# Layer-norm statistics, clearing, the own-chunk exchange and weight loads moved between the stages of an eight-core hybrid layer

### Which function is being tuned?

```python
# x: 2 x 2048 x 256, 16 heads of 16
x = x + attn_a(layernorm(x), wq, wk, wv, wo, head_dirs, scale)
x = x + ffn(layernorm(x), router_w, router_b, expert_w, expert_b)
x = x + attn_b(layernorm(x), w_qkv, b_qkv, w_out, b_out)
x = x + ffn(layernorm(x), router_w, router_b, expert_w, expert_b)
# attn_a: causal softmax of q3.k3*scale + (q3.dir)(k3.dir), q3 and k3 3 wide per head
# attn_b: scores (1 + arccos(cos(q,k)))**-3.2, scaled by row and column sums, then by the row
# ffn: softmax router over 8 experts, the top one's product times its probability
```

### Which lines change?

The load stage and the first root stage are gone: the projections of A load the rows and take statistics, root and reciprocal chunk by chunk. Their stores start with each part instead of with all three. GpSimd clears A's stacks in that stage (whole ones, 128 partitions). The exchange that puts the own chunk first is done at the end of attention A, on the rows X in step 14, on the outputs VO of 15 heads in step 15, and on the last head's at the end. The output weights of A are loaded in A's projections, those of projection B during the first feed-forward part.

```diff
-        def load_stage():
...
+        def project_a_stage(buffers, wo):
...
+                        load_rows(0)
+                        sp.dma_start(identf[:], io["ident"]).then_inc(ident_in, 16)
+                        load_rows(1)
                         sp.dma_start(wqk[:], ...).then_inc(weights_in, 16)
...
+                        load_rows(2)
+                        load_rows(3)
+                        sp.dma_start(own[:], io["own"]).then_inc(later_in, 16)
+                        sp.dma_start(wo[:], ...).then_inc(later_in, 16)
+                        sp.wait_ge(cleared, 1)
+                        sp.dma_start(upper[:, BANK - P:], io["masks"][0]).then_inc(later_in, 16)
...
+                        for c in range(0, NCH):
+                            sp.wait_ge(z_taken, c * 3 + 2)
+                            store(c, 0)
+                            sp.wait_ge(z_taken, c * 3 + 3)
+                            store(c, 1)
+                            sp.wait_ge(split, c * 3 + 3)
+                            store(c, 2)
...
+                    @block.gpsimd
+                    def _(pool):
+                        link(nc.gpsimd.memset(upper[:], 0.0))
+                        for stack in q1 + k1 + q2:
+                            nc.gpsimd.memset(stack[:].bitcast(mybir.dt.uint32), 0)
+                        for stack in k2:
+                            nc.gpsimd.memset(stack[:], 1.0)
...
                     def _(dve):
+                        def statistics(n):
+                            dve.wait_ge(x_in[n], 16)
+                            chunk_stats(Linked(dve, stat_steps, n * CHUNK_STEPS), n, st)
                         def normalise(n):
+                            dve.wait_ge(rooted, n + 1)
+                            scales = RS[:, ds(n * CH, CH)]
+                            nc.vector.reciprocal(scales, scales).then_inc(scales_ready, 1)
+                            dve.wait_ge(scales_ready, n + 1)
...
+                        statistics(0)
                         normalise(0)
+                        statistics(1)
                         for n in range(NCH):
...
                                 nc.vector.tensor_copy(dst, psV[...]).then_inc(v_taken, 1)
+                            if n + 2 < NCH:
+                                statistics(n + 2)
                             dve.wait_ge(z_taken, n * 3 + 2)
                             nc.vector.tensor_tensor(rest[:], z[:], part[0][:], ALU.subtract).then_inc(split, 1)
...
                     def _(act):
+                        root(0)
                         act.wait_ge(weights_in, 64)
                         copy_turned(0, 0)
+                        root(1)
...
                             nc.scalar.activation(part[0][:], z[:], ACT.Copy).then_inc(z_taken, 1)
+                            if n + 2 < NCH:
+                                root(n + 2)
...
-        def attention_a_stage():
+        def attention_a_stage(buffers):
...
-                        for stack in q1 + k1:
-                            nc.vector.memset(stack[0:HALF_ROWS, :].bitcast(mybir.dt.uint32), 0)
...
+                        def own_chunk_first(chunk, kept):
+                            first = chunk(0)
+                            link(nc.vector.tensor_copy(kept, first))
+                            for c in range(1, NCH):
+                                mine = own[:, c:c + 1]
...
+                                link(nc.vector.copy_predicated(first, mask, chunk(c)))
+                                link(nc.vector.copy_predicated(chunk(c), mask, kept))
...
+                            elif s == H - 2:
+                                normalise(before)
+                                own_chunk_first(rows, kept_rows[:])
                             else:
                                 normalise(before)
+                                dve.wait_ge(normalised, H - 1)
+                                own_chunk_first(out_of(slice(0, H - 1)), kept_out[:, 0:H - 1, :])
                         normalise(H - 1)
+                        dve.wait_ge(normalised, H)
+                        own_chunk_first(out_of(slice(H - 1, H)), kept_out[:, H - 1:H, :])
...
-        def own_first_stage():
...
-        load_stage()
-        rstd_stage("ln1")
-        project_a_stage()
-        attention_a_stage()
-        out_project_and_ffn("oa", "wo", None, "ln2", "f1", NCH, True)
-        own_first_stage()
-        rstd_stage("ln3")
-        project_b_stage()
+                project_a_stage(buffers, wo)
+                attention_a_stage(buffers)
+            weights_b, load_b = project_b_weights(ctx)
+            out_project_and_ffn("oa", "wo", None, "ln2", "f1", NCH, True, wo, load_b)
+            rstd_stage("ln3")
+            project_b_stage(weights_b)
```

More of the change, by code:

```diff
@@ L119, in _, with buffers_a @@
                         nc.vector.reciprocal(RS[:], RS[:])
-        def load_stage():
[L123 to L145, removed]
+        def buffers_a(ctx):
+            q1 = [sb(f"aa_q1_{i}", [P, T], BF16, ctx=ctx) for i in range(2)]
+            k1 = [sb(f"aa_k1_{i}", [P, T], BF16, ctx=ctx) for i in range(2)]
+            q2 = [sb(f"aa_q2_{i}", [P, T], BF16, ctx=ctx) for i in range(2)]
+            k2 = [sb(f"aa_k2_{i}", [P, T], BF16, ctx=ctx) for i in range(2)]
+            vst = [sb(f"aa_vst{i}", [P, NT, 32], ctx=ctx) for i in range(2)]
+            upper = sb("aa_upper", [P, BANK], ctx=ctx)
+            identb = sb("aa_identb", [P, P], BF16, ctx=ctx)
+            mparts = sb("aa_mparts", [P, P], BF16, ctx=ctx)
+            zeros = sb("aa_zeros", [P, NT], ctx=ctx)
+            rsum = sb("aa_rsum", [P, CH, CH], ctx=ctx)
+            own = sb("aa_own", [P, NCH], mybir.dt.int32, ctx=ctx)
+            return q1, k1, q2, k2, vst, upper, identb, mparts, zeros, rsum, own
+        def project_a_stage(buffers, wo):
+            q1, k1, q2, k2, vst, upper, identb, mparts, zeros, rsum, own = buffers
             with ExitStack() as ctx:
@@ L150, in sem @@
                     return ctx.enter_context(nc.semaphore("pa_" + name))
+                st = stats_scratch("pa", ctx)
                 wqk = sb("pa_wqk", [P, KC, 112], ctx=ctx)
@@ L165, in project_a_stage @@
                 psZ = ps("pa_psZ", [P, CW], ctx=ctx)
-                weights_in, normed, transposed, xnT_ready = sem("weights_in"), sem("normed"), sem("transposed"), sem("xnT_ready")
+                x_in = [sem(f"x_in{c}") for c in range(NCH)]
+                ident_in, weights_in, later_in = sem("ident_in"), sem("weights_in"), sem("later_in")
+                stat_steps, rooted, scales_ready = sem("stat_steps"), sem("rooted"), sem("scales_ready")
+                normed, transposed, xnT_ready = sem("normed"), sem("transposed"), sem("xnT_ready")
                 v_ready, v_taken, q_ready, q_taken = sem("v_ready"), sem("v_taken"), sem("q_ready"), sem("q_taken")
                 z_ready, z_taken, split, stored = sem("z_ready"), sem("z_taken"), sem("split"), sem("stored")
+                cleared = sem("cleared")
                 with nc.Block() as block:
@@ L171, in _, with load_rows @@
                     def _(sp):
+                        def load_rows(c):
+                            sp.dma_start(X[:, c * CH:(c + 1) * CH, :],
+                                         io["x"][c * CW:(c + 1) * CW].rearrange("(t p) c -> p t c", p=P)).then_inc(x_in[c], 16)
+                        load_rows(0)
+                        sp.dma_start(identf[:], io["ident"]).then_inc(ident_in, 16)
+                        load_rows(1)
                         sp.dma_start(wqk[:], io["wqk"].rearrange("(k p) n -> p k n", p=P)).then_inc(weights_in, 16)
-                        sp.dma_start(wv[:], io["wv"].rearrange("(k p) n -> p k n", p=P)).then_inc(weights_in, 16)
@@ L174, in _ @@
                         sp.dma_start(spread[:], io["spread"]).then_inc(weights_in, 16)
                         sp.dma_start(qscale[:], io["qscale"]).then_inc(weights_in, 16)
+                        sp.dma_start(wv[:], io["wv"].rearrange("(k p) n -> p k n", p=P)).then_inc(weights_in, 16)
+                        load_rows(2)
+                        load_rows(3)
+                        sp.dma_start(own[:], io["own"]).then_inc(later_in, 16)
+                        sp.dma_start(wo[:], io["wo"].rearrange("(k p) n -> p k n", p=P)).then_inc(later_in, 16)
@@ L176, in _, with store @@
+                        sp.wait_ge(cleared, 1)
+                        sp.dma_start(upper[:, BANK - P:], io["masks"][0]).then_inc(later_in, 16)
                         n_store = 2 * len(A_TERMS)
-                        for c in range(0, NCH):
-                            sp.wait_ge(split, c * 3 + 3)
+                        def store(c, which):
                             for s, half in (("q", 0), ("k", 1)):
                                 for j, terms in enumerate(A_TERMS):
-                                    src = part[terms[half]][64 * half:64 * half + 64, :]
```

(141 more changed lines are left out.)

9 lines of the change are left out of this document (removed).

### Where does the old version spend its time?

How to read it: one execution, slowest core, us unless ns; L and a number is a source line. 1 busy time by engine, 2 the same in 40 slices (tenths; PEclk the granted TensorE clock), 3 DMA queues, 4 the chain that set the end, 5 groups by cost and what they waited for, 6 DMA issues and landing times. The chain is left out here.

```text
span 3037.6 us, 29733 instructions; the slowest of 8 cores (3015.2 to 3037.6 us)
## 1 busy us (share of the span) xinstructions
PE 2216.8 (73%) x10468; PEld 792.5 (26%) x10468; DVE 2534.5 (83%) x3509; ACT 2367.1 (78%) x2101; POOL 911.3 (30%) x524
## 2 busy tenths in 40 slices
PE   5599999989545786676866767667676686676856
PEld 3122222254221222222222222222222222222213
DVE  3788887066558999999999999999999999999943
ACT  1077776500127899999999999999999999999991
POOL 0022222100010153362542624426244262452600
PEclk8589987699765898898988989889888898888987
DMA  2100000100120000000000000000000000000001
GB/s 66 27 12 17 17 18 12 32 0 1 36 63 21 11 1 11 11 1 11 2 9 11 1 11 9 2 11 1 11 11 1 11 1 11 11 1 1 1 0 40
DMA packets 28115, 39.69 MB, mean 13 GB/s; under 512 B 5824, under 2 KB 22976, under 8 KB 27968
## 3 DMA queue, kind: packets, MB, share of 16 engines
q1 hardware_dynamic: 27968, 37.79, 4.8%
HBM read 27.62 MB, written 9.96 MB: 12 GB/s over the span
## 5 line engine op out<-in xcount | busy, mean ns | idle before, releaser
L1427 POOL TENSOR_TENSOR ab_f<-ab_f 128x3072 f32<-128x3072 f32 (+2 forms) x150 | 794.7, 5307 | 1183.0 <-DVE ab_neg L1351 1183.0
L1280 PE MATMUL ab_psX<-ab_f,ab_per_right 128*128 128x512 f32 x768 | 433.6, 647 | 301.3 <-ACT ab_f L1457 301.1
L1345 DVE TENSOR_SCALAR ab_f<-ab_psC 128x1024 f32<-128x1024 f32 (+1 forms) x614 | 597.6, 1033 | 49.4 <-PE ab_psC L1251 26.3
L1361 DVE TENSOR_TENSOR ab_f<-ab_psC,ab_f 128x1024 f32<-128x1024 f32 (+1 forms) x615 | 590.7, 1033 | 5.5 <-PE ab_psC L1255 3.7
L1251 PE MATMUL ab_psC<-ab_qs,ab_ks 97*128 97x512 bf16 (+1 forms) x1024 | 393.1, 422 | 168.0 <-DVE ab_f L1345 93.9
L1466 ACT ACTIVATE ab_f<-ab_f 128x2048 f32<-128x2048 f32 x256 | 492.0, 1922 | 1.0
L1251 PE MATMUL ab_psC<-X 97*128 97x512 bf16 (+1 forms) x1024 | 380.2, 407 | 118.9 <-DVE ab_f L1345 85.0
L1443 ACT ACTIVATE ab_f<-ab_f 128x4096 f32<-128x4096 f32 x128 | 454.8, 3608 | 3.2 <-POOL ab_f L1427 2.3
L1475 ACT ACTIVATE ab_f<-ab_f 128x4096 f32<-128x4096 f32 x128 | 450.9, 3603 | 1.8 <-DVE ab_f L1361 1.6
L1255 PE MATMUL ab_psC<-ab_neg,ab_two 128*128 128x512 fp8e4 x1024 | 410.0, 400 | 0.0
L546 ACT ACTIVATE aa_pt<-aa_ps 128x512 f32<-128x512 f32 (+3 forms) x640 | 302.6, 546 | 126.3 <-PE aa_ps L573 124.3
(11 more groups left out here) (183 smaller groups left out, 2001.1 us busy)
## 6 DMA issues: line engine op xcount, KB each, us to landing
f_ew<-in_expert_w SPq DMA_DIRECT2D x4, 1024.0 KB
aa_q<-parts_a_q SPq DMA_DIRECT2D x32, 96.0 KB
aa_k<-parts_a_k SPq DMA_DIRECT2D x32, 96.0 KB
parts_b_q<-pb_part SPq DMA_DIRECT2D x24, 128.0 KB
parts_b_k<-pb_part SPq DMA_DIRECT2D x24, 128.0 KB
X<-in_x SPq DMA_DIRECT2D x4, 512.0 KB, 7.7
parts_a_q<-pa_part SPq DMA_DIRECT2D x24, 64.0 KB, 1.9
parts_a_k<-pa_part SPq DMA_DIRECT2D x24, 64.0 KB, 1.9
```

The costliest lines, as they stand in the source:

```text
L1280: nc.tensor.matmul(psX[k % 2][:], per_right[:], f[:, i, c:c + BANK], start=True, stop=False)
L1345: last = nc.vector.tensor_scalar(place_of(n)[:, a:b, :], cosine, CLIP, -CLIP, ALU.min, ALU.max)
L1361: last = nc.vector.tensor_tensor(place_of(n)[:, a:b, :], numerator, place_of(n)[:, a:b, :], ALU.mult)
L1427: nc.gpsimd.tensor_tensor(cols, cols, cols, ALU.mult).then_inc(squared, 1)
```

### What were the times without the change?

| what | value |
|---|---|
| median of 3 runs | 3053.57 us (3031.39 to 3102.31) |
| the profiled execution | 3039.31 us, span of its slowest core 3037.6 us |
| busy: PE, DVE, ACT, POOL | 73%, 83%, 78%, 30% |
| first transposes of A's projections | 22.83 us |
| first scores of attention A | 103.42 us |
| first normalising of projection B | 788.95 us |
| 0 to 37 us: PE, DVE busy | 12.99, 13.60 us |
| 37 to 110 us: PE, DVE busy | 33.33, 30.66 us |

### What happened to the run time?

Run time went down by 1.0%.

The changed kernel took 3014.19 us (median of 18 runs, 2992.59 to 3059.81) against 3042.89 us of the kernel before (18 runs, 3024.98 to 3104.65). The ratio is 0.9895, 95% interval 0.9865 to 0.9925, so about 32 us less. Timed a second time, later, it took 2983.97 us (6 runs) against 3060.25 us (11 runs): ratio 0.9775, interval 0.9709 to 0.984.

The account below looks back on a forecast made before the run. The prediction took attention A to be bound by PE, busy 436 of 460 us. The start's 30 us and 16.5 us before projection B, with A's end about even, made 46 us off about 3041 us: 2995 us, range 2970 to 3025.

Parts of the forecast that it names:

- The start: Start up to A's first scores: earlier projecting, stores by part and clearing off the path, together 30 us less.
- the first z: In A's projections at the start: the first z was put about 14 us earlier.
- the transposes: At the start: PE's first transposes were put near 10 us instead of 22.83 us.
- the stores by part: A's projection loop: storing each part once made wins back two chunks' statistics (about 2.1 us) and perhaps 3 us.
- the clearing: Before attention A: clearing, from 86.29 us until the loads are issued, leaves the path, 13 us.
- The end of A: End of attention A: last head's operations cost 1.5 us, which the early output weights about return.
- The first two exchanges: End of attention A: two of the three exchanges fall into idle VectorE time.
- The seven operations of the last head: End of A: seven small operations at about 0.17 us or a little more each, 1.5 us.
- The passage into projection B: Before projection B: own-chunk stage (10.6 us) and 6.45 us weight wait, less half a microsecond, go: 16.5 us.
- The granted clock: Attention A, strongest way to slower: clock left at 0.75 instead of 0.85, 61 us more, kernel 3056 us.

### Why was the prediction right, and why the first timing showed less?

The main cause of the measured gain is that three serial stretches went away: in executions in which no core's clock fell, the cores took 2976.1 us with the changed kernel against 3021.8 us before (3022.0 us on the same chip), 45.7 us less. The forecast sum was 46 us. The three are the wait at the start until all chunks were loaded and had their statistics, VectorE's clearing in front of attention A, and the own-chunk stage with the wait for weights behind it. The main cause of the smaller gain in the first timing (32 us by the ratio, 3014.19 us) is TensorE's granted clock, which fell to 0.81 on some cores and so set the slowest core; timed again, with falls in only one of six executions, the same kernel took 2983.97 us. The direction was right both times, and both medians lie in the forecast range of 2970 to 3025 us. Where in the range they lie is in part luck: the forecast took its 46 us off 3041 us, the time of an execution whose slowest core had itself lost 18 us in A to a fall (440.7 us against 422.7 us on a core that kept its clock). In the later executions without falls the middle time was 2982 us, 13 us under the 2995 us forecast; in the first set, mostly with falls, it was 3014 us, 19 us over it.

Stage by stage, averaged over the eight cores of two profiled executions without falls, on two chips (the kernel before run again, then the changed one run again), each stage taken between the first matmuls that bound it (for the output projection and projection B the first with their weights):

| stretch | before | after | difference | forecast |
|---|---|---|---|---|
| start to A's first scores | 103.2 us | 74.7 us | -28.5 | -30 |
| A's first scores to the output projection | 484.8 us | 485.6 us | +0.8 | about 0 |
| output projection to the feed-forward logits | 26.9 us | 27.0 us | +0.1 | 0 |
| logits to projection B | 162.6 us | 146.8 us | -15.8 | -16.5 |
| projection B to attention B | 129.7 us | 128.6 us | -1.1 | 0 |
| the rest | 2114.6 us | 2115.1 us | +0.5 | 0 |

- **The start, forecast 30 us.** Right in sum: 28.5 us by the table, and 29.8 us with the start alone changed and the rest as before. Its terms came out otherwise than forecast. Averaged over the same eight cores, the first z (the scaled q and k of the first chunk) came at 20.7 instead of 31.5 us, 10.8 us earlier and not 14: the transposes began at 8.8 to 12.0 us instead of 21.8 to 23.1 us, near the 10 us forecast, but GpSimd's clearing held up VectorE in front of them (last section). From the first z to the last store issued took 49.0 instead of 52.7 us, 3.7 us less where the forecast had perhaps 3; VectorE still waited for the value matmuls there (6.93 us against 6.77 us), and what the stores by part gave of it was not run alone. From the last store to A's first scores took 4.9 instead of 18.9 us, 14.0 us less, where the forecast had 13 for the clearing; clearing the stacks a second time at A's beginning cost 13.3 us.
- **The end of A, forecast about zero.** Right. The first two exchanges, some 17 us of VectorE work, lie where VectorE idles: averaged over eight cores the dense part of A was 426.6 us long without them and 427.6 us with the late part alone added. The seven operations of the last head take from 550.93 to 552.73 us on core 7 in the later execution without falls, 1.8 us; the output projection no longer waits for its weights, and the stage as a whole became 0.8 us longer.
- **The passage into projection B, forecast 16.5 us.** Right: the stretch became 15.8 us shorter, and the late part alone (this and the end of A, with the start as before) gained 15.2 us. The own-chunk stage is gone and normalising follows the reciprocal after 0.38 us instead of waiting 6.45 us for the weights.
- **The granted clock, which the forecast named only as the way to a slower time, in A, and gave no term in the sum.** This is the step that fell short. It feared a clock of 0.75 in A, against a row with 0.85; that row is of a core that had fallen, and a core that kept its clock shows 0.90 over A's dense part. With the change A ran at 0.84 to 0.90, and the largest loss came elsewhere, in the feed-forward part. In the first profiled execution of the changed kernel, TensorE was at 1.00 in most of the feed-forward part on core 0, which took 147.0 us for it, and at 0.79 on core 7, which took 178.0 us; PE was busy without a gap there, so the clock goes straight into the time. These are the same stretches of the two cores in windows of 40 us (window, length, PE, PEld, DVE, ACT, POOL busy with instruction counts, granted clock, DMA share, GB/s; core 0 and then core 7):

```profile
630.00:670.00 40.00, 39.48 (x119) 19.16 (x118) 27.92 (x78) 2.59 (x5) 0.00 (x0) 1.00 0.00 1
670.00:710.00 40.00, 39.75 (x120) 19.36 (x118) 25.51 (x66) 1.84 (x3) 0.00 (x0) 1.00 0.00 1
```

```profile
630.00:670.00 40.00, 40.00 (x99) 19.10 (x98) 22.36 (x61) 1.84 (x3) 0.00 (x0) 0.79 0.00 0
670.00:710.00 40.00, 40.00 (x100) 19.33 (x99) 22.02 (x61) 1.84 (x3) 0.00 (x0) 0.79 0.00 1
```

  In 40 us core 0 shows 119 matmuls, core 7 shows 99. Both cores opened this part at 0.50 (1.2 GHz), behind a stretch of 10 us between the output projection and the logits in which PE was busy for 2.3 us. With the same work behind them core 0 then rose to 1.00 (2.4 GHz) and core 7 only to 0.81, between the two levels (windows of 5 us, core 0 and then core 7):

```profile
590.00:595.00 5.00, 5.00 (x11) 2.87 (x12) 2.26 (x12) 0.23 (x1) 0.00 (x0) 0.50 0.00 0
595.00:600.00 5.00, 5.00 (x11) 2.11 (x10) 1.93 (x4) 0.00 (x0) 0.00 (x0) 0.86 0.00 0
600.00:605.00 5.00, 5.00 (x16) 2.15 (x15) 1.93 (x4) 0.59 (x1) 0.00 (x0) 1.00 0.01 3
```

```profile
605.00:610.00 5.00, 5.00 (x13) 3.15 (x14) 2.26 (x12) 0.23 (x1) 0.00 (x0) 0.50 0.00 0
610.00:615.00 5.00, 5.00 (x9) 2.12 (x8) 1.45 (x3) 0.00 (x0) 0.00 (x0) 0.66 0.00 0
615.00:620.00 5.00, 5.00 (x14) 2.09 (x13) 2.42 (x5) 0.59 (x1) 0.00 (x0) 0.81 0.01 3
```

  All eight cores of that execution also had stretches at 0.81 where A's dense part opens. Core 7 from 160 to 210 us, in this execution and in the later one without falls:

```profile
160.00:210.00 50.00, 48.77 (x371) 12.87 (x367) 39.56 (x102) 32.22 (x70) 10.63 (x39) 0.78 0.06 17
```

```profile
160.00:210.00 50.00, 47.22 (x397) 14.15 (x393) 45.28 (x121) 37.25 (x83) 12.21 (x45) 0.97 0.06 18
```

  That fits the 8 us by which even the executions with every core at 0.856 or more were longer in the first set (cores at 2984.0 us on average) than in the second (2976.1 us); none of those three was profiled, so it is not shown. As the time is that of the slowest of eight cores, one pair that falls in the feed-forward part is enough to lose 25 to 31 us. A fall costs less where TensorE doesn't set the pace: cores 4 and 5 of that execution stood at a mean of 0.79 from 930 to 1850 us, in attention B, where ScalarE was busy for 889 of 920 us and PE for 701, and took 2127 us from its first scores to their end, against 2114 and 2117 us on cores 0 and 1 at 0.88.

  The Trainium skill, "TensorE: Matmul & The Clock Gate", section "Seeing it yourself", describes a peak-current limiter that takes "the whole die to K/N = 13/16". The value agrees with the 0.81 of the trace. The extent does not: cores 2 and 3 were at 0.79 in the feed-forward part while cores 0 and 1 of the same die were at 1.00. And it isn't held whenever all cores work: in the later profiled execution no core had a stretch at 0.81.

- **What was ruled out.** The late part does not slow A by more than about 1 us, nor the feed-forward part (147.20 us with it alone, PE busy 137.73 us). The earlier start does not by itself bring the fall at A's opening: with the start alone, A's dense part began at 120 to 122 us on every core and none fell in the profiled execution, while in the execution profiled before the change cores 2 and 3 of the kernel before stood at 0.81 there. What starts a fall, and whether the changed kernel meets it more often, stays open.

### What carries over to other kernels?

Serial stretches between stages (a load, a clearing, an exchange that only one engine does, a wait for weights at the head of a stage) can be priced from the timeline by their start and end, and the prices add: 29.8 us with the changed start alone and 15.2 us with the late part alone, 45.7 us together. When a program runs on eight cores and counts the slowest, read span and clock of every core before judging a 1% change; compare cores that kept the same clock, then say how often others don't, and look whether the profile that a forecast starts from is itself one with a fall. Work of 17 us moved to VectorE's idle time beside attention A, where TensorE is busy for 406 of 426 us, was free here to within about 1 us.

### What was not expected of the hardware?

- The granted clock fell by pairs: in the first profiled execution of the changed kernel cores 2 and 3 and cores 6 and 7 had the feed-forward part at a mean of 0.76 to 0.80 and took 171 to 178 us for it, the four others 146 to 147 us.
- GpSimd's clearing held up VectorE's normalising. Two fills of 128x2048 bf16 ran on GpSimd from 6.72 to 10.45 us; the four normalisings that began at 7.38 us took 4.46 us, where four take 1.38 us later in the same stage, and the transposes got the first tile at 8.85 us and the next at 10.65 us, each just behind the end of a fill. In the later execution without falls they began at 9.12 us on core 7 and took 2.89 us. On core 0 of that execution it was the two small operations in front of the root that were held up (2.40 and 2.33 us instead of 0.17 and 0.16 us), while statistics beside the same fills took the 1.06 us that they take without one:

```profile
6.72 3.56 POOL L216 MEMSET aa_k<- 128x2048 bf16 x2
6.84 1.06 DVE L92 BATCH_NORM_STATS2 pa_moments<-X 128x6 f32<-128x256 f32 x3
8.36 2.40 DVE L98 TENSOR_SCALAR STATS<-pa_meanvar 128x4 f32<-128x4 f32 x1
8.44 2.33 DVE L99 TENSOR_SCALAR STATS<-pa_meanvar 128x4 f32<-128x4 f32 x1
```

  On the 32 cores of the four profiled executions with the changed start the first transposes came only at 8.8 to 8.9, 10.6 or 12.0 us. From the longer normalisings on core 7 (2.89 and 4.46 us, less 1.38 us) the first chunk is delayed by an estimated 1.5 to 3 us. The order of the fills wasn't changed to test it. The Trainium skill, "SBUF — State Buffer", section "Who interferes with whom", has GpSimd and VectorE share a port pair under an exclusive lock; the trace agrees, as the first two tiles come one per fill.
